# The results of the last two expert tiles by TensorE products instead of scatter and reload; GpSimd sums groups 12 to 14; tile order in four parts

**Trace summary.** How to read it: one execution, slowest core, us unless ns; L and a number is a source line. 1 busy time by engine, 2 the same in 40 slices (tenths; PEclk the granted TensorE clock), 3 DMA queues, 4 the chain that set the end, 5 groups by cost and what they waited for, 6 DMA issues and landing times.

```text
span 418.6 us, 13355 instructions
## 1 busy us (share of the span) xinstructions
PE 387.3 (93%) x4810; PEld 325.3 (78%) x4810; DVE 250.6 (60%) x930; ACT 215.4 (51%) x488; POOL 182.4 (44%) x266
## 2 busy tenths in 40 slices
PE   8869999899999999999998899996999999999970
PEld 7646778578777777778776687985899999999960
DVE  0355666666877787777778845667444343343682
ACT  1535556446655665666465445643445555555510
POOL 1212235245354435443544264763764555545431
PEclk9999999999999999999999999999999999999995
DMA  7997054526444754464353131210322222225863
GB/s 218 300 336 222 29 103 92 118 77 202 134 89 171 188 124 112 152 185 140 85 182 114 31 78 39 67 51 26 85 72 63 78 77 64 78 65 182 276 219 115
DMA packets 48206, 52.73 MB, mean 126 GB/s; under 512 B 15504, under 2 KB 35280, under 8 KB 48144
## 3 DMA queue, kind: packets, MB, share of 16 engines
q1 hardware_dynamic: 43120, 41.58, 34.9%
q0 software_dynamic: 4768, 10.28, 8.1%
q10 hardware_dynamic: 272, 0.26, 0.2%
HBM read 42.62 MB, written 9.74 MB: 125 GB/s over the span
## 4 chain that ended last, share of the span: by engine, by line
PE 78%; DMA 8%; DVE 6%; issue 3%; ACT 2%; POOL 1%; DVEq 1%; SPq 1%; ACTq 0%; POOLq 0%
PE xa L1549 15%; PE sa L1340 6%; PE turn L1316 6%; PE gp L1605 5%; PE sa L1605 5%; PE sa L1290 4%; PE xa L1340 4%; PE xa L1438 3%; PE xa L1453 3%; PE sa L1405 3%; PE sa L1508 3%; PE xa L1290 3%; PE xa L1466 3%; PE turn L1576 2%; PE turn L1290 2%
## 5 line engine op out<-in xcount | busy, mean ns | idle before, releaser
L1549 PE MATMUL xa<-ctxT,ctx_in 128*128 128x128 f32 x624 | 77.6, 275 | 2.9 <-DVE ctxT L1214 2.9
L1549 PEld LDWEIGHTS xa<-ctxT,ctx_in 128*128 128x128 f32 x624 | 76.1, 192 | 5.2 <-DVE ctxT L1214 3.3
L671 POOL DMA_INDIRECT choice_rows<-exp_scaled,ids x39 | 39.3, 1007 | 55.4 <-DVE exp_scaled L1244 53.0
L582 POOL TENSOR_TENSOR var_eps<-mean_var,eps 128x1 f32<-128x1 f32 x48 | 10.0, 208 | 90.5 <-DVE mean_var L857 88.6
L708 ACT COPY ctxT<-turn 128x512 f32<-128x512 f32 x64 | 37.3, 589 | 20.9 <-PE turn L1316 20.9
L660 POOL DMA_INDIRECT ctxT<-normed_rows,ids x39 | 38.2, 981 | 18.3 <-issue 10.3
L823 ACT COPY ctx_in<-w 128x1024 f32 x39 | 40.6, 1046 | 10.9 <-issue 6.9
L1214 DVE TENSOR_TENSOR ctxT<-xa,b_cols 128x512 f32<-128x512 f32 x39 | 27.0, 692 | 29.5 <-PE xa L1549 22.9
L628 POOL DMA_INDIRECT slots<-slot_row,place_slot x32 | 32.1, 1003 | 11.2 <-issue 10.2
L829 ACT COPY ctxT<-turn 128x256 f32<-128x256 f32 x39 | 14.5, 372 | 42.9 <-PE turn L1290 38.0
L1316 PE MATMUL turn<-cst,ctx_in 128*128 128x128 f32 x224 | 33.9, 276 | 0.5 <-DMA ctx_in<-in_ctx 0.5
(11 more groups left out here) (191 smaller groups left out, 830.4 us busy)
## 6 DMA issues: line engine op xcount, KB each, us to landing
ctx_in<-in_ctx SPq DMA_DIRECT2D x14, 1024.0 KB, 6.4
w<-in_W SPq DMA_DIRECT2D x16, 512.0 KB, 5.0
x_in<-in_x SPq DMA_DIRECT2D x16, 128.0 KB, 3.0
ctx_last<-in_ctx SPq DMA_DIRECT2D x16, 128.0 KB
w<-in_ctx SPq DMA_DIRECT2D x2, 1024.0 KB, 10.1
normed_rows<-xn SPq DMA_DIRECT2D x16, 128.0 KB, 1.9
ctx_in<-choice_rows SPq DMA_DIRECT2D x8, 256.0 KB, 3.5
out<-x SPq DMA_DIRECT2D x8, 256.0 KB, 2.5
```

The source lines that it names most:

```text
L671: nc.gpsimd.indirect_dma_start(out=choice_rows, out_offset=bass.IndirectOffsetOnAxis(ap=ids[:, t.slot, 2:3], axis=0), in_=exp_scaled[:, t. ...
L1549: last = mm(xa[t.pair][:, m * P:(m + 1) * P], w1_now[:, t.pair, k, m * P:(m + 1) * P], xgT[:, t.pair, k], start=(k == 0), stop=(k == DC - 1))
```

**Old kernel.**

- time, median of 3 runs: 422.27 us (420.65 to 426.65)
- the profiled execution: its own time, its span in the profile: 420.44 us, 418.6 us
- busy: PE, DVE, ACT, POOL: 387.3, 250.6, 215.4, 182.4 us
- mean granted TensorE clock: 0.985 of full speed
- L1605 matmul of one 128x128 weight block with 256 columns, mean: 380 ns
- L1240 VectorE add of a 128x256 PSUM bank and the bias, mean near the end: 425 ns
- out<-x stores: KB each, median from issue to landing: 256.0 KB, 2.5 us

**Reference program.**

```python
# cut to the part that matters; x has been updated by both attentions
x_flat = x.reshape(-1, 256)
gates = softmax(x_flat @ gate_W)
tk_g, tk_i = top_k(gates, 2)                 # two experts of each token
tk_g = tk_g / (sum(tk_g, axis=-1, keepdims=True) + 1e-08)
cw = sum(one_hot(tk_i, 8) * tk_g[..., None], axis=1)
out = x_flat
for e in range(8):
    h = relu(x_flat @ W1[e] + b1[e])         # 256 -> 512
    out = out + cw[:, e:e+1] * (h @ W2[e] + b2[e])   # 512 -> 256
```

**Change tried.**

- The tiles' order is made in four parts (CUTS has 15 too), so that the last two tiles hold rows of group 15 only. They are not scattered (KEPT = 2); the rows of choice_rows for group 15 are zeroed early in the kernel.
- routes builds a 0/1 matrix per kept tile from the tile's token numbers; TensorE multiplies it with the tile's exp_scaled, both tiles into one PSUM bank, and last_group on VectorE adds the bank to x3 of group 15 beside the loaded rows.
- The last chunk's load waits for 37 tiles in place of 39. GpSimd adds groups 12, 13 and 14; VectorE's sums of chunks 0 to 3 are split over two steps, and chunks 4 and 5 stand in front of the last tile's bias and scaling. SyncE stores groups 12 and 13, then 14; ScalarE's queue stores group 15.

```diff
@@ -39,8 +39,9 @@
...
 CHUNKS = 4
-CUTS = (12, 14, 16)
+CUTS = (12, 14, 15, 16)
 STAGES = len(CUTS) * E
+KEPT = 2
 ROPE_BASE = 10000.0
@@ -59,7 +60,8 @@
...
 C_UP_TO = C_EARLIER + P
-C_END = C_UP_TO + E * E
+C_ROW = C_UP_TO + E * E
+C_END = C_ROW + P
@@ -86,7 +88,8 @@
...
     c[:, C_EARLIER:C_EARLIER + P] = p[:, None] < p[None, :]
-    c[:, C_UP_TO:C_END] = np.tri(E).reshape(1, E * E)
+    c[:, C_UP_TO:C_ROW] = np.tri(E).reshape(1, E * E)
+    c[:, C_ROW:C_END] = np.arange(P) + (G - 1) * P
     return c
@@ -188,7 +191,7 @@
...
     cut = min(c for c in CUTS if c >= (q + 1) * GC)
-    return (cut * P * TOP - E) // P + E
+    return min((cut * P * TOP - E) // P + E, TILES - KEPT)
@@ -358,6 +361,8 @@
...
         exp_scaled = sb("exp_scaled", [P, 2, D])
+        kept_token = sb("kept_token", [P, KEPT])
+        own_row = k_ropes[:].rearrange("p h b t -> p (h b t)")[:, 0:KEPT * P].rearrange("p (n r) -> p n r", n=KEPT)
         unused = ctx_in[:, 1].rearrange("p b s d -> p (b s d)")
@@ -498,6 +503,8 @@
...
                     sp.dma_start(normed_rows[N:N + P], exp_scaled[:, 0]).then_inc(spare_ready, 16)
+                    for k in range(TOP):
+                        sp.dma_start(choice_rows[k * N + (G - 1) * P:(k + 1) * N], exp_scaled[:, 0]).then_inc(spare_ready, 16)
                 if a.index() in (2, 3):
@@ -558,15 +565,21 @@
...
+            def store_groups(first, groups):
+                sp.dma_start(out[first * P:(first + groups) * P].rearrange("(g p) d -> p g d", p=P),
+                             x3[:, first:first + groups]).then_inc(out_stored, 16)
+
             def store_chunk(q):
                 sp.wait_ge(s["combined"], q + 1)
-                sp.dma_start(out[q * GC * P:(q + 1) * GC * P].rearrange("(g p) d -> p g d", p=P),
-                             x3[:, q * GC:(q + 1) * GC]).then_inc(out_stored, 16)
+                store_groups(q * GC, GC)
             run((load_chunk, 0), (load_chunk, 1), (load_chunk, 2), (load_chunk, 3), (store_chunk, 0), (load_chunk, 4), (store_chunk, 1),
-                (load_chunk, 5), (store_chunk, 2), (load_chunk, 6), (store_chunk, 3), (store_chunk, 4), (store_chunk, 5), (store_chunk, 6),
-                (load_chunk, 7), (store_chunk, 7))
-            sp.wait_ge(out_stored, 16 * COMBINE)
+                (load_chunk, 5), (store_chunk, 2), (load_chunk, 6), (store_chunk, 3), (load_chunk, 7), (store_chunk, 4), (store_chunk, 5))
+            sp.wait_ge(s["x3_ready"], G + 2)
+            store_groups(G - 4, GC)
+            sp.wait_ge(s["x3_ready"], G + 4)
+            store_groups(G - 2, 1)
+            sp.wait_ge(out_stored, 16 * (COMBINE + 1))
...
...
@@ -684,8 +697,20 @@
...
                     gather_after(t)
-                scatter_out(t)
+                if not (isinstance(t.i, int) and t.index() >= TILES - KEPT):
+                    scatter_out(t)
             tiles(pool, step)
+
+            def add_choices(q, groups, done):
+                both = choices[q % CHUNKS][:, :, 0:groups]
+                part = slice(q * GC, q * GC + groups)
+                pool.wait_ge(choice_loaded[q], 16 * TOP)
+                nc.gpsimd.tensor_tensor(both[:, 0], both[:, 0], both[:, 1], ALU.add).then_inc(s["x3_ready"], 1)
+                pool.wait_ge(s["x3_ready"], done + 1)
+                nc.gpsimd.tensor_tensor(x3[:, part], x3[:, part], both[:, 0], ALU.add).then_inc(s["x3_ready"], 1)
+
+            add_choices(COMBINE - 2, GC, G)
+            add_choices(COMBINE - 1, 1, G + 2)
@@ -842,9 +867,12 @@
...
             tiles(act, step)
-            wait_scattered(act, TILES)
+            wait_scattered(act, TILES - KEPT)
             act.wait_ge(s["combined"], COMBINE - CHUNKS)
             load_choice(act, 1, COMBINE - 1)
+
+            act.wait_ge(s["combined"], COMBINE)
+            act.dma_start(out[(G - 1) * P:G * P], x3[:, G - 1]).then_inc(out_stored, 16)
@@ -1147,7 +1175,7 @@
...
-                done = EARLY_STEPS
+                done = EARLY_STEPS + len(CUTS) - 3
                 first = cst[0:1, C_FIRST:C_FIRST + E]
@@ -1169,14 +1197,15 @@
...
                 nc.vector.tensor_scalar(stage_start[:, STAGES:STAGES + 1], stage_end[:, STAGES - 1:STAGES], -float(P), float(E * N), ALU.mult, ALU.add).then_inc(s["table_step"], 1)
-                dve.wait_ge(s["table_step"], done + 10)
+                dve.wait_ge(s["table_step"], done + 7 + len(CUTS))
                 nc.vector.scalar_tensor_tensor(out=stage_start[:, 0:STAGES].rearrange("p (s e) -> p s e", e=E),
...
                                                in1=first.unsqueeze(1).broadcast_to([1, len(CUTS), E]), op0=ALU.mult, op1=ALU.add).then_inc(s["table_step"], 1)
-                dve.wait_ge(s["table_step"], done + 12)
+                dve.wait_ge(s["table_step"], done + 9 + len(CUTS))
                 nc.vector.tensor_tensor(stage_skip[:], stage_start[:, 1:STAGES + 1], stage_start[:, 0:STAGES], ALU.subtract).then_inc(s["table_step"], 1)
-            LATE_STEPS = EARLY_STEPS + 13
+            TABLE_STEPS = EARLY_STEPS + 13 + 2 * len(CUTS)
+            LATE_STEPS = EARLY_STEPS + 7 + 2 * len(CUTS)
@@ -1214,25 +1243,54 @@
...
-            sums = {33: (0,), 34: (1,), 35: (2, 3), 36: (4,), 37: (5,), 38: (6, 7)}
+            sums = {33: 0, 34: 1, 35: 2, 36: 3}
...
                     hidden(following)
+                if isinstance(t.i, int) and t.index() - 1 in sums:
+                    sum_end(sums[t.index() - 1])
                 expert_out(t)
-                if isinstance(t.i, int):
-                    for q in sums.get(t.index(), ()):
-                        combine(q)
-
-            def combine(q):
+                if isinstance(t.i, int) and t.index() in sums:
+                    sum_of(sums[t.index()])
+                if isinstance(t.i, int) and t.index() == TILES - KEPT - 2:
+                    routes()
+                if isinstance(t.i, int) and t.index() == TILES - 2:
+                    for q in (4, 5):
+                        sum_of(q)
+                        sum_end(q)
+
+            def sum_of(q):
+                both = choices[q % CHUNKS]
+                dve.wait_ge(choice_loaded[q], 16 * TOP)
+                nc.vector.tensor_tensor(both[:, 0], both[:, 0], both[:, 1], ALU.add).then_inc(s["first_added"], 1)
+
+            def sum_end(q):
                 if q == 0:
...
                 part = slice(q * GC, (q + 1) * GC)
-                both = choices[q % CHUNKS]
-                dve.wait_ge(choice_loaded[q], 16 * TOP)
+                dve.wait_ge(s["first_added"], q + 1)
+                nc.vector.tensor_tensor(x3[:, part], x3[:, part], choices[q % CHUNKS][:, 0], ALU.add).then_inc(s["combined"], 1)
+
+            def routes():
+
+                for n in range(KEPT):
+                    t = early(TILES - KEPT + n)
+                    dve.wait_ge(ids_loaded[t.slot % LOOK], Tile(t.c // LOOK, t.c % LOOK).slot_visits() * 16)
+                    nc.vector.tensor_copy(kept_token[:, n:n + 1], ids[:, t.slot, 0:1]).then_inc(s["table_step"], 1)
+                dve.wait_ge(s["table_step"], TABLE_STEPS + KEPT)
+                for n in range(KEPT):
+                    nc.vector.tensor_scalar(own_row[:, n], cst[:, C_ROW:C_ROW + P], kept_token[:, n:n + 1], None, ALU.is_equal)
+
+            def last_group():
+                both = choices[(COMBINE - 1) % CHUNKS][:, :, 1]
+                dve.wait_ge(choice_loaded[COMBINE - 1], 16 * TOP)
                 nc.vector.tensor_tensor(both[:, 0], both[:, 0], both[:, 1], ALU.add).then_inc(s["first_added"], 1)
-                dve.wait_ge(s["first_added"], q + 1)
-                nc.vector.tensor_tensor(x3[:, part], x3[:, part], both[:, 0], ALU.add).then_inc(s["combined"], 1)
+                dve.wait_ge(s["first_added"], COMBINE - 1)
+                nc.vector.tensor_tensor(x3[:, G - 1], x3[:, G - 1], both[:, 0], ALU.add).then_inc(s["combined"], 1)
+                dve.wait_ge(s["combined"], COMBINE - 1)
+                dve.wait_ge(s["exp_ps"], TILES + 1)
+                nc.vector.tensor_tensor(x3[:, G - 1], sa[0][:, 0:D], x3[:, G - 1], ALU.add).then_inc(s["combined"], 1)
@@ -1280,6 +1338,7 @@
...
             tiles(dve, step)
+            last_group()
@@ -1627,6 +1686,10 @@
...
             tiles(pe, step)
+            for n in range(KEPT):
+                pe.wait_ge(s["exp_scaled_ready"], TILES - KEPT + n + 1)
+                last = mm(sa[0][:, 0:D], own_row[:, n], exp_scaled[:, (TILES - KEPT + n) % 2], start=(n == 0), stop=(n == KEPT - 1))
+            last.then_inc(s["exp_ps"], 1)
```

More of the change, by code:

```diff
@@ L623, in scatter @@
                 if isinstance(c.i, int) and c.index() == 0:
-                    pool.wait_ge(spare_ready, 32)
+                    pool.wait_ge(spare_ready, 16 * (2 + TOP))
                 pool.wait_ge(s["row_ready"], c.count())
```

**After the run.** The edit cost 0.85% of the run time.

| | before | changed |
|---|---|---|
| median of 20 runs each | 422.25 us (420.64 to 426.65) | 426.55 us (423.25 to 429.61) |
| ratio | 1 | 1.0085, 95% interval 1.0062 to 1.0107 |
| profiled execution: own time, span | 420.44, 418.6 us | 427.46, 425.6 us |

What follows compares the result with a forecast made beforehand. The prediction took a serial tail of scaling, scatter, load, adds and store to bound the kernel where the change acts. Net gain 5.7 - 1.5 = 4.2 us; from a median of 422.27 it expected 417.3 us, between 413.5 and 421.5.

Steps and rivals of the forecast that it cites:

- The forecast of the tail, 5.7 us shorter: End of the kernel: with the last two tiles out of scatter and reload, the tail gets 5.7 us shorter.
- the first chain: Tail: tile 36's scatter lands at 405.0, load to 408.7, GpSimd adds group 14 to about 410.2, store ends near 412.9.
- The second chain: Tail: VectorE scales the last tile at 408.4, TensorE product 0.4 us, add 0.42 us, store from about 409.9 to 412.6.
- The four sums of 0.69 us: VectorE, before the last tile's scaling: four sums of 0.69 us put it at 408.4 instead of 407.9.
- The strongest way to the other side: Later table delays loads and gathers; GpSimd adds and four sums run at double length; near 431 us; slower by over 2%: 0.04.
- The table, 1.5 us given back: Middle of the kernel: four parts grow one-partition table operations from 1x648 to 1x864, putting about 1.5 us on TensorE's path.
- the wait of 2.86 us that the forecast named: Middle of the kernel: TensorE waits 2.86 us behind the table work, so about 1.5 us go straight onto its path.
- The zero rows off the path: Early in the kernel: the stores of zero rows were taken to be off the path.

Runs made afterwards that it cites:

- the second trace of the changed kernel: The changed kernel run again with nothing altered, on another run's chip where the kernel before had 424.67 us: 428.34 us, ratio 1.0062 (1.0017 to 1.0106).

**Why the prediction was wrong.**

**The main cause.** The changed kernel is 0.85% slower (1.0062 to 1.0107) because GpSimd now has the last sum, of group 14. At the end of a kernel GpSimd's DRAIN (each engine's program ends with one) ends 8.9 to 9.1 us behind its last operation, and the program ends only when all engines have drained. The sum ended at 416.50 us, the drain at 425.41, while the last store had landed by 419.6. Adding a single memset of 128x1 elements on GpSimd, 0.10 us long, at the end of the kernel before cost 1.58% (0.89 to 2.27), and with the sums of groups 12 to 14 put on VectorE the changed kernel took 417.09 us where the kernel before had 420.43, ratio 0.9913 (0.9849 to 0.9976). With group 14's sum alone put on VectorE it was 0.9966 (0.9924 to 1.0008) where the changed kernel had 1.0062 (1.0017 to 1.0106).

**The forecast of the tail, 5.7 us shorter: wrong.** From the start of tile 36's down product to the end it was measured 1.4 us longer (21.7 us, 20.3 before; forecast 14.6). From the last tile's down product it is 2.7 us longer (16.4 us, 13.7 before), but that product starts 1.3 us sooner behind tile 36's, as TensorE no longer waits for ScalarE there. The step that failed is the first chain: that GpSimd adds group 14, SyncE stores it, and that store's landing ends the kernel near 412.9 us. Both chains of the forecast ended at a store; the one that ends last is GpSimd's own, with no DMA and no result in it, and the forecast put its drain at nothing. With the forecast's own end of the sum, 410.2 us, 8.9 us of drain and the 0.2 us that the kernel before has behind it give 419.3, which is 0.7 us later than the 418.6 of before. The other 0.7 us come before the drain: the sum's two operations took 1.19 and 0.81 us where 0.73 each was forecast, 0.5 us more, and the rest stands ahead of them. The page of the kernel before hid the drain: the last store landed at 418.09, SyncE drained at 418.29 and GpSimd at 418.39, so the tail looked fully explained by scatter, load, adds and store. By these records, shortening that chain alone would have brought nothing there, unless GpSimd's last operation moved forward too, as the kept tiles make it do.

**The second chain was mis-sized too.** The forecast had VectorE's scaling of the last tile end 10.1 us behind the start of tile 36's down product; in the changed kernel it ended 12.0 us behind it. The four sums of 0.69 us in front of it were sized right: with all sums on VectorE, and so nothing beside them, it ended 10.3 us behind. The other 1.7 us come with GpSimd's adds, which were taken to run beside VectorE for free. They do not: beside them a scaling took 1.13 us in place of 0.35 and a sum 1.63 in place of 0.69. The strongest way to the other side named such doubled lengths, but not what ended the kernel, and in the changed kernel this chain's store had landed 6 us before the end, so its miss did not set the time. With the drain out of the way, all sums on VectorE gave a tail of 15.6 us from tile 36's down product, 4.7 less than before, not 5.7. The Trainium skill, SBUF — State Buffer, section "Who interferes with whom", states that VectorE and GpSimd have one port pair as an exclusive lock, which the second to come waits for in full. These rows agree in the order, not in the full wait: the scaling of 1.13 us ended at 411.44, 0.15 us behind GpSimd's add that had begun before it, which is less than the 0.35 us that it takes alone.

**The table, 1.5 us given back: right.** With four parts in place of three the operations over 1x648 elements (0.82 us) became 1x864 (1.05 us), and TensorE's two waits there grew from 0.49 and 2.86 us to 1.43 and 3.54: 1.6 us. Only 0.7 us of it fell on the wait of 2.86 us that the forecast named, 0.9 us on the one ahead of it. With that alone the kernel had ratio 1.0032 (0.9966 to 1.0098), too wide to show it; the trace shows it.

**The zero rows off the path: right within the noise.** With the wider constants and the zero rows alone the ratio was 0.9991 (0.9958 to 1.0024). The 0/1 matrix was not run alone.

**The sum.** Tail +1.4 (the second trace of the changed kernel: +1.1) and table +1.6 give +2.7 to +3.0 us; the ratio of 1.0085 is +3.6 us, its interval +2.6 to +4.5. In the same way all sums on VectorE give -4.7 + 1.6 = -3.1 us, where its ratio is -3.7 us (-6.3 to -1.0). Of the 7.0 us between the two profiled spans, 2.3 are a later start of this one execution, seen at 273 us, and 1.0 are lost between the table's wait and tile 33's down product, where this trace has a stretch at half the granted clock (296.4 to 299.8 us) and that of the kernel before has none. Such a stretch was in six of the other seven traces; in the two of them that keep the old order of the tiles 0.8 us were lost there. That leaves 0.7 us in small steps, whose cause was not looked for.

**What stays open.** What GpSimd does in its 9 us is not known, nor whether a kernel without indirect DMAs on GpSimd has them; all kernels run here have such DMAs. Whether the drain and not the store sets the time of the kernel before, where they stand 0.1 us apart, was not tried.

**What to carry to other kernels.**

Give GpSimd's last instruction a time of its own in every forecast of a tail: in this kernel anything on it, however small, must have ended some 9 us before the last store lands. An end of the span with no engine busy and no DMA moving is the sign; look there before counting the chain that ends at a store. A gain on one chain counts only down to the next that ends beside it, and in the kernel before two of them stood 0.1 us apart. And measure a tail from a point that the change leaves alone: from the last tile's down product the changed kernel's seemed 2.7 us longer, from tile 36's it was 1.4.

**What the runs showed of the hardware.**

- A VectorE scaling of 128x256 took 1.13 us beside a GpSimd add of 128x512, 0.35 alone; a VectorE sum of 128x512 took 1.63 us, 0.69 alone. The GPSIMD Engine Reference of the Trainium skill, section "Specifications", lists the SBUF interfaces as shared with VectorE, which fits.
- Behind TensorE's wait at the late table the granted clock went to 0.50 of full speed, the lower of its two levels (1.2 GHz), for 3.4 us in six traces and for 6.8 us in one, with waits of 2.84 and 2.86 us as with 3.5 us. In the trace of the kernel before, with 2.86 us, it stayed at 1.00: the same matmuls that took 2.05 us there took 3.24 us in the changed kernel's trace. So one trace of each kernel compares this stretch by chance.
